# LSTM states: one VectorE product, its rounded high part copied by ScalarE, its low part one operation later

### Which function is being tuned?

```python
def step(carry, x_t):
    h, c = carry
    g = x_t @ Wih.T + h @ Whh.T + bias
    i, f, gg, o = jnp.split(g, 4, axis=-1)
    c = jax.nn.sigmoid(f) * c + jax.nn.sigmoid(i) * jnp.tanh(gg)
    h = jax.nn.sigmoid(o) * jnp.tanh(c)
    return ((h, c), None)
...
for p in range(1, MAX_SKIP + 1):
    nw = Tv // p
    wins = h[:, :nw * p, :].reshape(Bv * nw, p, Hd)
    last = _lstm_last(Wih[p - 1], Whh[p - 1], bih[p - 1], bhh[p - 1], wins)
    idx = jnp.arange(nw) * p + (p - 1)
    h = h.at[:, idx, :].set(last.reshape(Bv, nw, Hd))
```

### What was edited?

VectorE no longer multiplies `o` by `tanh(c)` twice. It writes the float32 state once; ScalarE copies it with rounding into the high part. The copy stands behind the first two gates that ScalarE evaluates after the tanh, or at the end of those gates' unit. VectorE subtracts for the low part after the first cell multiply of its next unit, or ahead of the next state.

```diff
+        def result_of(n, k):
+
+            unit = units[n]
+            if unit.last:
+                return (runs_of(t[k], unit.runs, unit.kept) for t in (hx, hx_hi, hx_lo))
+            return (t[k][:, 0:unit.size] for t in (st, st_hi, st_lo))
...
                     act.activation(gate[k][:, g, 0:size], ps[k][:, g, 0:size],
                                    ACT.Tanh if g == 2 else ACT.Sigmoid,
                                    bias=bias[:, 2, units[n].p - 1, g:g + 1]).then_inc(activated[k], 1)
-                    if late and j == 1:
-                        squash(i, *late)
+                    if j == 1:
+                        raise_high(i)
+                        if late:
+                            squash(i, *late)
+                raise_high(i)
+
+            behind = dict(unit=None)
+
+            def raise_high(i):
+
+                if behind["unit"] is None:
+                    return
+                n, k = behind["unit"]
+                h, hi, _ = result_of(n, k)
+                act.wait_ge(state[k], i * NU + n + 1)
+                act.activation(hi, h, ACT.Copy).then_inc(high[k], 1)
+                behind["unit"] = None
 
             def squash(i, n, k):
+                if n < NL:
+                    behind["unit"] = (n, k)
...
                 if q == 0:
                     dve.tensor_tensor(c, ga(0), ga(2), ALU.mult).then_inc(cell_ready[k], 1)
+                    split_state(i)
                 else:
...
                     dve.tensor_tensor(ig, ga(0), ga(2), ALU.mult).then_inc(own[k], 1)
+                    split_state(i)
...
+            behind = dict(unit=None)
+
+            def split_state(i):
+
+                if behind["unit"] is None:
+                    return
+                n, k = behind["unit"]
+                h, hi, lo = result_of(n, k)
+                dve.wait_ge(high[k], i * NL + n + 1)
+                dve.tensor_tensor(lo, h, hi.bitcast(F32), ALU.subtract).then_inc(low[k], 1)
+                behind["unit"] = None
 
             def output(i, n, k):
...
-                    h, hi, lo = (runs_of(t[k], unit.runs, unit.kept) for t in (hx, hx_hi, hx_lo))
-                else:
-                    h, hi, lo = (t[k][:, 0:unit.size] for t in (st, st_hi, st_lo))
+                h = next(result_of(n, k))
+                split_state(i)
...
                 dve.wait_ge(squashed[k], i * NU + n + 1)
-                if n < NL:
-                    dve.tensor_tensor(hi, o, c, ALU.mult).then_inc(high[k], 1)
                 dve.tensor_tensor(h, o, c, ALU.mult).then_inc(state[k], 1)
                 if n < NL:
-                    dve.wait_ge(high[k], i * NL + n + 1)
-                    dve.wait_ge(state[k], i * NU + n + 1)
-                    dve.tensor_tensor(lo, h, hi.bitcast(F32), ALU.subtract).then_inc(low[k], 1)
+                    behind["unit"] = (n, k)
```

### Where does the old version spend its time?

The page is one execution under the profiler, slowest core; times in us unless marked ns, Lnnn a source line. Parts: engine busy times, 40 slices in busy tenths (PEclk is TensorE's granted clock), DMA queues, the critical chain, the costliest instruction groups (busy, mean ns, idle before and its releaser), DMA issues. The chain is left out here.

```text
span 2808.2 us, 38649 instructions
## 1 busy us (share of the span) xinstructions
PE 2612.4 (93%) x13989; PEld 2210.5 (79%) x13989; DVE 2070.2 (74%) x3537; ACT 1535.2 (55%) x2473; POOL 459.3 (16%) x260
## 2 busy tenths in 40 slices
PE   7689999799999998999999998998989898999988
PEld 7578887799999996888887876777868687878744
DVE  8767666567777756776756866878797877787877
ACT  2674554646666555343444344767776675444456
POOL 2100011100011003233301421001101102213420
PEclk9999999799999999999999999999999999999999
DMA  9545444412222327986677774101112217877626
GB/s 375 169 153 183 168 156 141 161 46 76 76 76 91 91 74 244 321 277 232 227 264 264 261 257 154 48 33 51 53 44 55 80 30 224 312 265 246 216 105 255
DMA packets 306973, 460.20 MB, mean 164 GB/s; under 512 B 18496, under 2 KB 143456, under 8 KB 303584
## 3 DMA queue, kind: packets, MB, share of 16 engines
q1 hardware_dynamic: 303328, 445.23, 47.1%
q10 hardware_dynamic: 3456, 12.58, 1.1%
HBM read 369.51 MB, written 88.23 MB: 163 GB/s over the span
## 5 line engine op out<-in xcount | busy, mean ns | idle before, releaser
L1248 PE MATMUL l_acc<-l_a_hi,l_g_hi 128*128 128x512 f32 x1344 | 526.9, 392 | 15.4 <-DVE l_g_lo L1162 15.4
L1248 PE MATMUL l_acc<-l_a_lo,l_g_hi 128*128 128x512 f32 x1344 | 524.3, 390 | 0.0
L1248 PE MATMUL l_acc<-l_a_hi,l_g_lo 128*128 128x512 f32 x1344 | 524.1, 390 | 0.0
L1689 PE MATMUL n_acc<-n_hb,n_p 128*128 128x129 f32 x4096 | 472.5, 276 | 24.8 <-DVE n_p L1615 19.6
L1689 PEld LDWEIGHTS n_acc<-n_hb,n_p 128*128 128x128 f32 x4096 | 464.5, 192 | 28.9 <-issue 15.2
L1081 ACT ACTIVATE l_a_hi<-ring_a 128x1024 fp32r<-128x1024 f32 x168 | 178.1, 1060 | 475.6 <-PE l_acc L1248 453.1
L1615 DVE SCALAR_TENSOR_TENSOR n_p<-ring_a,n_cols,c_mT 128x2048 f32<-128x2048 f32 x128 | 296.9, 2346 | 92.1 <-ACT ring_a L1578 73.7
L1044 POOL TENSOR_TENSOR ring_h<-ring_h 128x512 f32<-128x512 f32 x120 | 230.7, 1927 | 762.7 <-DMA ring_h<-h 344.9
L1159 DVE TENSOR_TENSOR l_a_lo<-ring_a,l_a_hi 128x1024 fp32r<-128x1024 f32 x168 | 229.0, 1363 | 159.7 <-ACT l_a_hi L1081 159.5
L2319 ACT ACTIVATE r_gate<-r_ps,r_bias 128x512 f32<-128x512 f32 (+2 forms) x504 | 296.2, 642 | 79.8 <-PE r_ps L2491 57.0
L1248 PEld LDWEIGHTS l_acc<-l_a_hi,l_g_hi 128*128 128x128 f32 x1344 | 253.2, 188 | 70.2 <-issue 12.1
(11 more groups left out here) (266 smaller groups left out, 4334.4 us busy)
## 6 DMA issues: line engine op xcount, KB each, us to landing
ring_a<-in_adjT_dram SPq DMA_DIRECT2D x288, 512.0 KB, 4.4
ring_h<-h SPq DMA_DIRECT2D x192, 256.0 KB, 4.9
ring_h<-h2b SPq DMA_DIRECT2D x96, 256.0 KB, 4.7
l_raw<-in_rows_dram SPq DMA_DIRECT2D x64, 256.0 KB, 3.0
l_raw<-in_adjT_dram SPq DMA_DIRECT2D x64, 256.0 KB, 3.8
x_ends<-x SPq DMA_DIRECT2D x16, 1024.0 KB, 8.9
x<-x_ends SPq DMA_DIRECT2D x16, 1024.0 KB, 7.2
l_xt<-in_x_dram SPq DMA_DIRECT2D x30, 512.0 KB, 3.5
```

The source lines that it names most:

```text
L1248: last = pe.matmul(acc[:, i], lhs[:, g % RING, b * D:(b + 1) * D], rhs[:, g % RING, cc * CW:(cc + 1) * CW], start=(j == 0 and lhs is g_hi ...
L1689: last = pe.matmul(acc[:, k, o:o + D + 1], pr[:, j % DEPTH, t * P:(t + 1) * P], hb[:, b.par, j], start=(j == 0 and o == 0), stop=(j == T - 1),
```

### How long did it take before?

| quantity | before |
|---|---|
| time, median of 3 (lowest to highest) | 2812.82 us (2805.61 to 2818.81) |
| profiled execution: its time, its span | 2810.04 us, 2808.2 us |
| TensorE matmul busy, whole span | 2612.4 us (93%) |
| VectorE busy | 2070.2 us (74%) |
| ScalarE busy | 1535.2 us (55%) |
| in 1950 to 2100 us, amid the recurrences: TensorE, VectorE, ScalarE busy | 134.59, 123.28, 106.66 us of 150 |
| granted TensorE clock, same stretch | 0.97 |

### Did it help?

New time over old: 1.0203, so slower.

The changed kernel takes 2869.24 us (median of 4, 2866.07 to 2876.53) against 2812.47 us before (median of 4): a ratio of 1.0203, 95% interval 1.0190 to 1.0215. It is 57 us slower.

The account below looks back on a forecast made before the run. The prediction took a VectorE-ScalarE loop to bound the short units and TensorE mostly the others. Loop loss of 9 us a pair, less returned time, left 5 a pair, 20 in all: 2830 us, range 2803 to 2852.

Parts of the forecast that it names:

- a loop over both engines: Short units: ScalarE's copy waits for VectorE's state, so a turn takes 3.85 us per batch, 7.7 per unit; slower by over 0.5% 0.55.
- Over five to six such units, where they follow each other, that is 9 us a pair: Consecutive units without a forget gate: 1.7 us more for each than now, 9 us lost per pair.
- the forecast's 1.7 for each: Each short unit: 7.7 us by the loop, 1.7 us more than the 5.97 us of before.
- Units with a forget gate ... little moves there: Units with a forget gate: mostly paced by TensorE, whose matmuls for the other batch hide a later low part.
- Returned time: Where VectorE was late for the next unit: 1.8 us back, and about as much at the other turns together.
- Net: Recurrence stage: loop loss less returned time, 5 us a pair, 20 us in all.
- A short unit's count on ScalarE: Units without a forget gate: by count, ScalarE's work for both batches rises from 4.8 to 6.0 us.

### Why was the prediction half right?

The main cause of the 57 us: ScalarE executes in order, and the new copy stands where the state it reads is still being made. In the trace after, ScalarE waits 44.7 us for that state, in 64 places, and the gates behind the copy come late for VectorE, whose waits for gates grow from 43 to 185 us. With the copy reading tanh(c) in place of the state, at the same spot and of the same size, the kernel took 2823.41 us: 46 of the 57 us come back when this wait is taken out. With the copy moved behind two further gates wherever the next unit allows it, all else as changed, it took 2826.15 us.

The prediction had the mechanism and the direction, and it was 39 us too low, because its sum over the places was wrong. Units are numbered 0 to 17 within a pair of batches; "short" means without a forget gate.

- Slower, by a loop over both engines: right. The turn was put at 3.85 us per batch (cell product, older low part, state, copy, two gates) and 7.7 per unit; the trace has 3.75 and 7.50.
- "Over five to six such units, where they follow each other, that is 9 us a pair": this step failed, and with it the size. Such a turn is made wherever a tanh is put off into the next turn, also from a forget-gate unit into a short one; ScalarE's wait stands in 16 turns of a pair (64 in four pairs), where the forecast counted 10 to 12. Measured from the start of a state to that of the next unit's, in the third pair, the first three units lost 4.3 us, near the 5.1 that the forecast's 1.7 for each would give. But unit 4, with a forget gate before a short one, lost 0.9, unit 5, short, 3.0, units 6 and 7 3.0, units 8 to 10 1.7, units 11 to 14 3.2, and units 15 to 17 0.7: 16.8 us in all, against 9. Moving the copy two gates later gave 15.3 of the pair's net 16.1 us back, so most of these losses came from where the copy stood; 1.1 us of unit 5's loss and 1.5 of units 11 to 14's stayed.
- Work that had been free entered the loop: in unit 5 ScalarE normalises four blocks for 1.63 us. Before, the unit needed 5.98 us with them; after, they stood between the copy and the next gates, and the unit needed 9.03, which is 1.53 more than the 7.50 of a short unit without them.
- "Units with a forget gate ... little moves there": right for those away from short units (0.7 us over units 15 to 17), wrong for those beside them.
- Returned time, put at about 4 us a pair: this term failed too. Unit 3, in which VectorE had been late, gave 0.8 us where 1.8 were expected, and the other transitions gave nothing; they lost. Net was forecast at 5 us a pair and came to 13 to 17.
- The two other halves of the change had no term in the sum. With the wait removed the kernel was still 10 us slower than before. The 136 copies alone cost 12 us and the put-off subtraction alone 6. That the VectorE multiply taken out, 80 us of busy time, pays part of this back is an inference: no run takes out the multiply alone. In the last three units, all with a forget gate, nothing of it is seen (40.8 us against 40.1).
- A short unit's count on ScalarE, 6.0 us for ten operations: too high by a little. Without a gap they follow at 0.55 us, 5.5 in all, so the run of short units could have become faster than the 5.97 of before, and a unit in it did take 5.5 us in the two kernels in which the wait was removed or mostly avoided.

The Trainium skill, Perfetto Trace Analysis, section Optimizing Scalar/DVE Operations, says that with VectorE saturated it may make sense to hand some work to ScalarE. Here VectorE was without a gap in the short units, and the traces bear the hint out only for the two kernels without the wait or with little of it: 5.5 us for a short unit against 5.97, yet no gain for the whole (2823.41 and 2826.15 us against 2813.50).

### What carries over to other kernels?

Before moving an operation to an engine with free time, ask how old its operand will be when that engine reaches it: on an engine that works in order, a wait of 0.87 us delays all that stands behind it, and here the operations behind it were what the producer itself needed next. Count every place where such a circle closes, not only the obvious run, and look for work that was free because the engine had slack. If the hand-over is wanted, put the consumer a few operations behind the producer's end: with two more gates between tanh and copy, 43 of the 57 us came back here. Even so, no version with the copy on ScalarE beat the kernel before.

### What did the runs show beside this?

A wait can grow much and cost little: TensorE waited 12.7 us for a short-lived state's low part before, and 30.9 to 35.7 us in three kernels that are only 0.2 to 0.45% slower than before (the subtraction put off alone, the copy without its wait, the copy two gates later). Such a total tells where an engine stood, not what it cost.

One VectorE product on 512 columns took 4.29 us in place of 0.69, while GpSimd's subtraction of 128x2048 elements ran for 4.78 us beside it (from 2029.88 us). VectorE before, 2028 to 2036 us:

```profile
2030.92 4.29 DVE L2397 TENSOR_TENSOR r_cell<-r_gate 128x512 f32<-128x512 f32 x1 [0.80 <-ACT r_gate L2319]
2035.14 0.68 DVE L2399 TENSOR_TENSOR r_cell<-r_gate,r_cell 128x512 f32<-128x512 f32 x1
```

GpSimd's row:

```profile
2029.88 4.78 POOL L2279 TENSOR_TENSOR r_raw_lo<-ring_a,r_raw_hi 128x2048 fp32r<-128x2048 f32 x1 [54.60 <-ACT r_raw_hi L2339]
```

The Trainium skill, SBUF — State Buffer, section SBUF: two separate sides, states that the two engines share a pair of ports as an exclusive lock: against a GpSimd operation that reads SBUF, a VectorE operation with two SBUF inputs is blocked for the whole of it if GpSimd started first. The rows agree: GpSimd started first, and the product ended at 2035.21, after GpSimd's end at 2034.66. Such a product of 4.1 to 4.3 us stands six times in every one of the six kernels, so it explains none of the difference.
